# A recommendation tower on one core: ten tables looked up by one-hot matmuls in place of eight

**Profile.** One profiled execution on the slowest core, in us unless ns is written; L12 is line 12 of the kernel. 1 busy time (PEld: TensorE's weight loads), 2 busy tenths in 40 slices (PEclk: granted clock), 3 DMA queues, 4 the chain that ended last, 5 costly groups with the idle time before them and its releaser, 6 DMA issues. The chain is left out here.

```text
span 427.0 us, 8018 instructions
## 1 busy us (share of the span) xinstructions
PE 358.9 (84%) x2794; PEld 339.0 (79%) x2794; DVE 252.3 (59%) x713; ACT 149.3 (35%) x314; POOL 291.7 (68%) x313
## 2 busy tenths in 40 slices
PE   0616468878999889999999999999988987999967
PEld 0416458878998879899999998899778986999855
DVE  3356658839683577656856685677566582543420
ACT  1022233343342334254425442544243332344322
POOL 6777406777777777777777777777777777777330
PEclk9967779989999999999999999999999998899979
DMA  4444833252524533253325432543244325222110
GB/s 82 154 151 152 218 121 76 69 117 75 99 56 85 119 69 88 70 109 80 89 71 113 86 76 68 114 83 78 73 103 84 82 62 102 73 59 56 21 19 0
DMA packets 30665, 37.39 MB, mean 88 GB/s; under 512 B 9699, under 2 KB 24332, under 8 KB 30642
## 3 DMA queue, kind: packets, MB, share of 16 engines
q0 software_dynamic: 10240, 19.74, 22.5%
q1 hardware_dynamic: 20402, 17.35, 14.0%
HBM read 33.96 MB, written 0.01 MB: 80 GB/s over the span
## 5 line engine op out<-in xcount | busy, mean ns | idle before, releaser
L343 POOL DMA_INDIRECT rows<-in_table,ids_now x298 | 283.9, 953 | 108.7 <-issue 89.6
L670 DVE TENSOR_SCALAR onehot<-ids_all,row_number 125x256 fp32r<-125x256 int32 x472 | 146.7, 383 | 23.3 <-DMA ids_all<-in_ids_t 23.1
L386 PE MATMUL layer<-onehot,table_hi 125*128 125x256 f32 x472 | 124.0, 300 | 16.1 <-ACT fieldsT L545 10.6
L402 PE MATMUL gram_ps<-fieldsT 128*122 128x104 f32 x1024 | 120.9, 273 | 7.5 <-DVE gram L728 4.6
L402 PEld LDWEIGHTS gram_ps<-fieldsT 128*122 128x122 f32 x1024 | 116.7, 191 | 12.1 <-issue 6.2
L386 PE MATMUL layer<-onehot,table_lo 125*128 125x256 f32 x472 | 119.8, 291 | 0.0
L386 PEld LDWEIGHTS layer<-onehot,table_hi 125*128 125x128 f32 x472 | 94.6, 200 | 19.2 <-ACT fieldsT L545 12.9
L386 PEld LDWEIGHTS layer<-onehot,table_lo 125*128 125x128 f32 x472 | 94.7, 201 | 0.0
L728 DVE COPY gram<-gram_ps 26x208 f32<-26x208 f32 x120 | 43.5, 363 | 67.8 <-DMA pairs<-gram 32.9
L371 PE MATMUL turned<-ident,rows 128*128 128x128 f32 x298 | 51.7, 286 | 36.4 <-DMA rows<-in_table,ids_now 22.7
L575 ACT ACTIVATE gram<-gram_ps 26x208 f32<-26x208 f32 x120 | 40.6, 338 | 90.4 <-PE gram_ps L402 58.6
(11 more groups left out here) (40 smaller groups left out, 182.4 us busy)
## 6 DMA issues: line engine op xcount, KB each, us to landing
ids_all<-in_ids_t SPq DMA_DIRECT2D x59, 125.0 KB
rows<-in_table,ids_now POOLq DMA_INDIRECT x298, 3.0
gram<-in_table SPq DMA_DIRECT2D x8, 500.0 KB
denseT<-in_dense SPq DMA_DIRECT2D x8, 128.0 KB, 6.7
h<-in_w SPq DMA_DIRECT2D x3, 256.0 KB, 16.8
pairs<-gram SPq DMA_DIRECT2D x15, 39.0 KB
w_sb<-in_w SPq DMA_DIRECT2D x1, 512.0 KB, 6.7
pairs<-gram SPq DMA_DIRECT2D x14, 34.5 KB
```

The source lines that it names most:

```text
L343: eng.indirect_dma_start(rows[:, h, f, :], None, gather_tables[f], bass.IndirectOffsetOnAxis(ap=ids_now[:, h, f:f + 1], axis=0))\
L386: mm = eng.matmul(layer_ps[bank_of(n, f)][:, 0:BS], part[:, f, c, :], onehot[:, f % OR, c, :], start=(c == 0 and part is table_hi), stop=( ...
L402: mm = eng.matmul(gram_ps[m % 2][0:GM, g, 0:QUADS * NI], left, right, start=True, stop=True)
L670: mm = eng.tensor_scalar(onehot[:, f % OR, c, :], ids_all[:, f % HALF, :], row_number[0:VP, c:c + 1], None, ALU.is_equal)
```

**Timings so far.**

- time, median of 3 runs: 429.36 us (429.12 to 433.06)
- span of the profiled execution: 427.0 us
- PE (matmul) busy: 358.9 us, 84%
- VectorE busy: 252.3 us, 59%
- ScalarE busy: 149.3 us, 35%
- GpSimd busy: 291.7 us, 68%
- gathers: 298
- one-hot comparisons on VectorE: 472, which is 59 lookups of 8

**Task.**

```python
e = stack([tbl_f[ids[:, f]] for f in range(26)], axis=1)
T = concatenate([dense[:, None, :], e], axis=1)          # 2048 x 27 x 128
Z = einsum('bnd,bmd->bnm', T, T)
z = Z[:, iu0, iu1]                                       # upper triangle, 351 pairs
h = concatenate([z, dense], axis=1)
h = maximum(h @ W_top1 + b_top1, 0)                      # 479 -> 512
h = maximum(h @ W_top2 + b_top2, 0)                      # 512 -> 256
y = h @ W_top3                                           # 256 -> 1
```

**Modification.**

- Ten tables are looked up by one-hot matmuls in place of eight. Tables of up to 1024 rows count, and each is padded to 1024 rows on 128 partitions. Block 0 looks up seven of them and gathers the other three; blocks 1 to 7 look up all ten. A tile has 19 gathers in block 0 and 16 in the others: 262 gathers and 77 lookups in all.
- The row numbers of the gathers are loaded once for all blocks, in two DMAs, and not tile by tile.
- Row numbers for the one-hot comparisons come in two DMAs of five fields for each block.
- The ring of one-hot tiles holds 7 half fields in place of 4 whole fields.
- Three Gram quadrants of four are evicted by ScalarE in place of two.
- All blocks are written out; the loop is gone.
- The three further tables are loaded and split in the first block's Gram stage, and stand in the place of the first layer's result until then.

```diff
+CHUNKS = 8
+ONEHOT_ROWS = P * CHUNKS
+ONEHOTS = (7, 10, 10, 10, 10, 10, 10, 10)
...
+    GATHERS = [NI - o for o in ONEHOTS]
...
-    OR = 4
-    AHEAD = 4
-    LOOP = (3, NB - 1)
+    HC = CHUNKS // 2
+    RING = 7
+    IDS_HALF = NO // 2
+    ACT_QUADS, DVE_QUADS = (1, 2, 3), (0,)
+    EARLY_ONEHOTS = [0, 2] + [1] * (NB - 2)
...
-        ids_now = sb("ids_now", [P, TB, NE + 1], I32)
+        gather_ids = sb("gather_ids", [P, NB * TB, NG_MAX], I32)
-        onehot = sb("onehot", [VP, OR, OC, BS], F32R)
+        onehot = sb("onehot", [P, RING, HC, BS], F32R)
...
         @block.sync
+            eng.dma_start(gather_ids[:, 0:TB, :], ids[:, 0:TB, :]).then_inc(first_ids_loaded, 16)
+            load_ids(0, 0)
+            load_unit(0)
+            eng.dma_start(gather_ids[:, TB:, :], ids[:, TB:, :]).then_inc(other_ids_loaded, 16)
+            load_unit(1)
+            load_dense(0)
+            load_unit(2)
+            load_ids(0, 1)
+            load_unit(ONEHOTS[0])
+            for f in range(STAGES, ONEHOTS[0]):
+                eng.wait_ge(lo_made, f - STAGES + 1)
+                load_unit(f)
...
+            for n in range(NB - 1):
+                eng.wait_ge(onehot_ready, 2 * (LOOKUPS[n] + IDS_HALF))
+                load_ids(n + 1, 0)
+                eng.wait_ge(onehot_ready, 2 * LOOKUPS[n + 1])
+                load_ids(n + 1, 1)
+                if n == 0:
+                    for f in range(ONEHOTS[0] + 1, NO):
+                        eng.wait_ge(lo_made, f)
+                        load_unit(f)
+                    eng.wait_ge(lo_made, NO)
+                    load_unit(NO)
+                    load_unit(NO + 1)
+                move_pairs(eng, n, 0, MOVES, pairs_moved[0])
...
         @block.gpsimd
-                for f in range(gathers(n)):
+                    for f in range(GATHERS[n]):
+                        if n > 0 and f % FG == 0:
+                            eng.wait_ge(turned, TURNS[n - 1][h] + f // FG + 1)
...
         @block.tensor
             def onehots(n, f):
+                for half in range(2):
+                    s = 2 * (LOOKUPS[n] + f) + half
+                    eng.wait_ge(onehot_ready, s + 1)
+                    for c in range(HC):
+                        for part in (table_hi, table_lo):
+                            mm = eng.matmul(bank(use)[:, 0:BS], part[:, f, half * HC + c, :], onehot[:, s % RING, c, :],
...
         @block.vector
+            def onehot_half(n, i):
+                f, half = i // 2, i % 2
+                s = 2 * LOOKUPS[n] + i
+                eng.wait_ge(ids_all_loaded[f // IDS_HALF], 16 * (n + 1))
+                if s >= RING:
+                    j, j_half = (s - RING) // 2, (s - RING) % 2
+                    if j_half:
+                        m = max(m for m in range(NB) if LOOKUPS[m] <= j)
+                        eng.wait_ge(bank_made, NUMBER["onehot", m, j - LOOKUPS[m]] + 1)
+                    else:
+                        eng.wait_ge(onehot_half_used, j + 1)
+                for c in range(HC):
+                    mm = eng.tensor_scalar(onehot[:, s % RING, c, :], ids_all[:, f, :],
+                                           row_number[:, half * HC + c:half * HC + c + 1], None, ALU.is_equal)
+                mm.then_inc(onehot_ready, 1)
...
-                    for q in (0, 1):
-                        to, of = quad_out(n, q, m)
-                        eng.tensor_copy(to, of).then_inc(gram_out_dve, 1)
+                for q in DVE_QUADS:
+                    to, of = quad_out(n, q, m)
+                    eng.tensor_copy(to, of).then_inc(gram_out_dve, 1)
...
+                for m in range(max(NH, TG[n] - 1)):
+                    if m < NH:
+                        gram_out(n, m)
+                    if m < TG[n] - 1:
+                        fields_out(n, 1, 1 + m)
+                    if n == 0 and ONEHOTS[0] + 1 + m < NO:
+                        split_low(ONEHOTS[0] + 1 + m)
```

More of the change, by code:

```diff
@@ L51, in dlrm_tower @@
     TB = BS // P
+    NO = onehot_tables.shape[1]
+    NG_MAX = len(gather_tables)
+    U1, U2 = w1.shape[2], w2.shape[1]
+    MOVES, K1 = pair_moves(1 + ids.shape[2] + min(ONEHOTS))
+    K1 = K1 + [D]
+    NF = 1 + NG_MAX + min(ONEHOTS)
+    NI = NF - 1
+    GATHERS = [NI - o for o in ONEHOTS]
+    assert D == P and max(K1) <= P and K1[0] == K1[1] and len(ONEHOTS) == NB and max(ONEHOTS) == NO
+    assert max(GATHERS) == NG_MAX
     QUADS = 4
@@ L58, in dlrm_tower @@
     FS = 32
-    NI = NF - 1
     GM = (QUADS - 1) * FS + NI
     FG = 4
-    TG = -(-NE // FG)
-    EV = TB * TG // 2
     C1, C2 = U1 // P, U2 // P
-    DRAINS = C1 + C2 + 1
-    HALF = -(-NO // 2)
-    OR = 4
-    AHEAD = 4
-    LOOP = (3, NB - 1)
-    NS = 3
-    NU = NO + TRIO + 1
-    assert AHEAD <= OR <= NO and AHEAD <= HALF and NE < TG * FG and AHEAD < NO and (TB * TG) % 2 == 0
+    HC = CHUNKS // 2
+    RING = 7
+    IDS_HALF = NO // 2
+    STAGES = 3
+    ACT_QUADS, DVE_QUADS = (1, 2, 3), (0,)
+    TG = [-(-g // FG) for g in GATHERS]
+    TURNS = [[TB * sum(TG[:n]) + h * TG[n] for h in range(TB)] for n in range(NB)]
+    LOOKUPS = [sum(ONEHOTS[:n]) for n in range(NB + 1)]
+    EARLY, EARLY_AT, LAYER3_AT = 2, NG - 2, NH + 1
+    EARLY_ONEHOTS = [0, 2] + [1] * (NB - 2)
+    USES = []
+    for n in range(NB):
+        USES += [("onehot", n, f) for f in range(EARLY_ONEHOTS[n], ONEHOTS[n])]
+        if n:
+            USES += [("layer1", n - 1, c) for c in range(C1)]
+        if 0 < n < NB - 1:
+            USES += [("layer2", n - 1, c) for c in range(C2)] + [("layer3", n - 1, 0)]
+        if n < NB - 1:
+            USES += [("onehot", n + 1, f) for f in range(EARLY_ONEHOTS[n + 1])]
+        else:
+            USES += [("layer2", n - 1, c) for c in range(C2)] + [("layer3", n - 1, 0)]
+    USES += [("layer1", NB - 1, c) for c in range(C1)]
+    USES += [("layer2", NB - 1, c) for c in range(C2)] + [("layer3", NB - 1, 0)]
+    NUMBER = {use: k for k, use in enumerate(USES)}
     with ExitStack() as ctx:
@@ L118, in dlrm_tower @@
         layer_ps = [ctx.enter_context(nc.psum_tensor(f"layer{k}", [P, 512], F32)) for k in range(2)]
-        ids_loaded = [sem(f"ids_loaded{h}") for h in range(TB)]
-        ids_all_loaded = [sem(f"ids_all_loaded{f}") for f in range(NO)]
+        NU = NO + TRIO + 1
+        first_ids_loaded = sem("first_ids_loaded")
+        other_ids_loaded = sem("other_ids_loaded")
+        ids_all_loaded = [sem(f"ids_all_loaded{k}") for k in range(2)]
         weights_loaded = sem("weights_loaded")
@@ L128, in dlrm_tower @@
         dense_loaded = sem("dense_loaded")
-        gathered = [[sem(f"gathered{h}_{f}") for f in range(NE + 1)] for h in range(TB)]
+        gathered = [[sem(f"gathered{h}_{f}") for f in range(NG_MAX)] for h in range(TB)]
         ident_zeroed = sem("ident_zeroed")
@@ L162, in dlrm_tower @@
                                          .rearrange("p (i b) -> p i b", b=P)
-        assert NS * OC * D <= NI * P and C1 * BS == 2 * U1 and C2 * BS == U1
-        w1_places = [h1[:, 0:C1 // 2, :], h1[:, C1 // 2:C1, :], h2[:, :, :]]
-        w1_places = [x.rearrange("p c b -> p (c b)") for x in w1_places] + [w1_stage[:, :]]
+        assert STAGES * CHUNKS * D <= NI * P and C1 * BS == CHUNKS * D == 2 * U1 and C2 * BS == U1
+        assert TB * NG_MAX * D >= NI * P
+        h1_flat = h1[:, :, :].rearrange("p c b -> p (c b)")
@@ L168, in unit @@
+        w1_places = [h1_flat[:, 0:U1], h1_flat[:, U1:2 * U1],
+                     h2[:, :, :].rearrange("p c b -> p (c b)"), h1_flat[:, 0:U1]]
         def unit(f):
             if f < NO:
-                place = gram[0:VP, f % NS * OC * D:(f % NS + 1) * OC * D]
+                place = gram[:, f * CHUNKS * D:(f + 1) * CHUNKS * D] if f < STAGES else None
+                if STAGES <= f < ONEHOTS[0]:
+                    g = f % STAGES
+                    place = gram[:, g * CHUNKS * D:(g + 1) * CHUNKS * D]
+                elif f >= ONEHOTS[0]:
+                    place = h1_flat
@@ L194, in counts, with last_block, gather_count, turned_to @@
[L194 to L201, removed]
+        def last_block(n):
+            return n == NB - 1
+        def gather_count(n, f):
+            return 16 * sum(GATHERS[m] > f for m in range(n + 1))
+        def turned_to(n, h, g):
+            m = min(FG, GATHERS[n] - g * FG)
             to = fieldsT[:, h * GR:(h + 1) * GR, :, 1 + g * FG:1 + g * FG + m].rearrange("p g q f -> p q g f")
-            of = turned_ps[k % 2][:, 0:m * P].rearrange("p (f q g) -> p q g f", f=m, g=GR)
+            of = turned_ps[(TURNS[n][h] + g) % 2][:, 0:m * P].rearrange("p (f q g) -> p q g f", f=m, g=GR)
@@ L216, in quad_out, with layer1_done, pairs_waits, move_pairs @@
             return gram_of(n, m // NH)[:, :, b:b + GT], of
[L220 to L228, removed]
+        def layer1_done(n):
+            return NUMBER["layer1", n, C1 - 1] + 1
+        def pairs_waits(eng, n, h):
+            eng.wait_ge(gram_out_act, len(ACT_QUADS) * (NG * n + NH * (h + 1)))
```

(264 more changed lines are left out.)

353 lines of the change are left out of this document (106 added, 247 removed).

**Predicted.** GpSimd's gathers (about 373 of 427 us) and a nearly full TensorE were taken as the bounds. Added lookups 33.9, transposes -5.4, gather waits -8.6, start -12, one-hot waits +4 gave +12 us: 441 us, range 421 to 455.

**After the run.** Slower: a run takes 5.3% more time than it did.

The kernel became slower: about 454 us in place of 429 to 431 us, a ratio of 1.053 (95% interval 1.047 to 1.060). Two of its four executions, 461 and 463 us, count as a slower state and are left out of the ratio; the median of all four is 457.7 us. The profiled execution took 454.43 us, and its span is 452.6 us against 427.0.

What follows compares the result with a forecast made beforehand.

Steps and rivals of the forecast that it cites:

- The direction, slower: Whole kernel: 441 us; chances 0.58 for slower by over 1%, 0.17 within 1%, 0.25 for faster by over 1%.
- 12 us forecast: Whole kernel: the sum of all gains and losses, 33.9 - 5.4 - 8.6 - 12 + 4, as added time.
- no longer ends last: GpSimd: 298 gathers become 262, some 45 us less there, so its queue no longer finishes last.
- The waits of TensorE for gathers: TensorE between 100 and 400 us: its 8.6 us of waiting for gathered rows would go.
- The waits of TensorE for one-hot tiles: Near the end of each block the ring of one-hot tiles runs empty: 4 us more of waits in all.
- TensorE's price: TensorE: 18 more lookups of 1.88 us add 33.9 us; 36 fewer transposes give back 5.4 us.
- The start: First block: GpSimd's 17.2 us gap goes; TensorE gains perhaps 12 us, still waiting for tables and splitting two more.

**Why the prediction was wrong.**

The main cause of the slowdown is that VectorE's unbroken runs of comparisons (those that make the one-hot tiles from the row numbers) hold up GpSimd's gathers: six times, 14 us each (the last in two pieces). With a wait of VectorE for its own result after every four comparisons, and nothing else changed, no gather took over 1.9 us and the kernel took 428.3 us in place of 454, which is 0.9935 of the kernel before. With a short memset of VectorE ahead of each run instead, the 14 us gathers went from four of six blocks, and the kernel took 425.6 us. Without the hold-ups the change would have been worth about 1%.

- The direction, slower, was right by luck: the path was another one. 441 us was given, with a range of 421 to 455. The median of the four executions, 457.7 us, lies above the range, the two shorter ones, 453.5 and 454.4 us, just inside; the slowdown of some 23 us (ratio 1.053) is about twice the 12 us forecast.
- The step that failed is that GpSimd's queue of gathers, 36 gathers or 45 us shorter, "no longer ends last". It took the old price of a gather, 0.95 us and 0.30 us between, as fixed. The median stayed (0.947 us), but the mean rose to 1.28 us, the last gather went out at 417 us and not at 393, and TensorE's last transposes waited for it. VectorE was looked at only for its sum, and for what TensorE waits for.
- The waits of TensorE for gathers, 8.6 us between 100 and 400 us, were to go; they were 13.2 us there. With the hold-ups gone TensorE waited for no gather in this stretch.
- The waits of TensorE for one-hot tiles, to which 4 us were added, went to zero in this stretch: held-up gathers leave VectorE undisturbed, and its 36 comparisons took 9.5 us in place of the 11.3 to 11.9 us that they take when gathers get in between.
- TensorE's price was about right as a total; its terms were not measured one by one. In the kernel with the hold-ups removed, the Gram matmuls of block 0 ended at 73.3 us and those of block 7 at 402.4, against 93.8 and 403.7 before: seven blocks cost 329 us in place of 310, that is 19 us more. The terms for them sum to 24: 33.9 for 18 more lookups, less 5.4 for 36 fewer transposes, less 8.6 for the waits, plus 4 for one-hot tiles.
- The start was sized too small: 12 us were put down, and 20 were won (73.3 us against 93.8). GpSimd's gap of 17.2 us before the second block's gathers went, and the first 20 us moved data at 284 GB/s in place of 116.
- So the two sides of the change, 20 us won at the start and 19 us lost in the blocks, cancel, and the 26 us by which the changed kernel is slower than with the waits are the hold-ups. They came in two ways: TensorE waited 25.0 us for gathers over the whole span, against 8.6 with VectorE's waits added, and its granted clock fell. These stretches of 50 us are of the changed kernel and then of the one with VectorE's waits (stretch, length, busy time of PE, its weight loads, VectorE, ScalarE and GpSimd, granted clock, DMA share, GB/s):

```profile
270.00:320.00 50.00, 47.11 (x352) 45.06 (x351) 30.34 (x99) 20.83 (x46) 41.03 (x30) 0.90 0.25 73
320.00:370.00 50.00, 46.63 (x366) 44.60 (x365) 28.18 (x94) 20.01 (x45) 41.29 (x29) 0.91 0.25 75
```

```profile
270.00:320.00 50.00, 48.81 (x402) 46.81 (x401) 34.08 (x105) 21.82 (x48) 33.62 (x34) 1.00 0.28 82
320.00:370.00 50.00, 48.22 (x396) 46.23 (x396) 33.49 (x104) 21.15 (x47) 27.41 (x27) 1.00 0.25 76
```

A clock of 0.90 over 50 us is 10 us at 1.2 GHz in place of 2.4, which is 5 us of full speed lost. In the changed kernel the clock fell to the lower level at about 204, 258, 306 and 361 us, each time right behind one or more waits of 0.9 to 1.9 us for a gather, and it averaged 0.95 between 100 and 400 us; with VectorE's waits, where TensorE did not wait for gathers, it was 1.00 there throughout. TensorE got through 352 matmuls in the first of these stretches and through 402 with VectorE's waits. The two ways overlap and were not told apart by a run.

What stays open: the kernel before had such runs of VectorE too, of up to 16 comparisons and about 5 us, and no gather in it took over 1.4 us. That may be luck of the moment; it is not shown, since no run put the hold-up into the kernel before, and the distance from a gather to the next comparison did not tell a held gather from a free one in every case (with 0.37 us one took 1.03 us and another 11.40). Nor was it told apart which part of the change made the runs long (36 comparisons in a row in place of 16): the ten lookups, the ring in half fields or the Gram quadrant moved to ScalarE.

**What to carry to other kernels.**

Where GpSimd issues gathers beside a busy VectorE, look at the longest gather and not at the mean, and set the long ones beside VectorE's runs without idle time: here a longer run cost far more than its own work, and a memset of 0.2 us ahead of it took most of that away. A cheap cure is to make VectorE wait for its own last result every few instructions; here 36 comparisons took 11.9 us with the waits, 11.3 us where gathers got in without them, and the cure gave back 26 us. An engine that is off the critical path by its own sum can still set the pace of the one that is on it.

**What the runs showed of the hardware.**

- A gather was held up for 14.06 us by 50 VectorE instructions in a row: 48 comparisons, each 0.34 us long and started 0.26 us apart, and two subtractions. The Trainium skill's page "SBUF — State Buffer", section "Who interferes with whom", says that VectorE and GpSimd share a pair of ports under an exclusive lock, that `tensor_scalar` is among the instructions that can take it, and that the loser is fully blocked while the other's instruction lasts. The trace agrees in that the gather is held up and ends 0.83 us behind VectorE's run. It goes beyond the page in the length: the gather stayed blocked not for one instruction but for all 50. No run here shows the ports themselves.
- The same run of 36 comparisons can hold a gather up or let all of them through (9.5 and 11.3 us long). Gathers with a comparison 0.51 us behind their start got in, and that comparison took 0.55 us in place of 0.34. Those held up had one 0.37 to 0.46 us behind, but that is no rule: of two with 0.37 us, one got in.
- Taking matmuls away from TensorE made nothing faster: 456.4 us with the hold-ups and 436.4 without them (one execution each), against 454 and 428.3 with all the matmuls, at a mean granted clock of 0.925 and 0.886, against 0.936 and 0.980.
